# Layer 3 of a four-layer graph network: the gate multiplied on ScalarE, the sum with the rows on GpSimd, for pairs 0 to 5

**Trace summary.** One profiled execution on the slowest core, in us unless ns is written; L12 is line 12 of the kernel. 1 busy time (PEld: TensorE's weight loads), 2 busy tenths in 40 slices (PEclk: granted clock), 3 DMA queues, 4 the chain that ended last, 5 costly groups with the idle time before them and its releaser, 6 DMA issues.

```text
span 319.1 us, 4755 instructions; the slowest of 8 cores (316.6 to 319.1 us)
## 1 busy us (share of the span) xinstructions
PE 301.4 (94%) x1652; PEld 256.9 (81%) x1652; DVE 218.8 (69%) x633; ACT 125.3 (39%) x266; POOL 88.8 (28%) x95
## 2 busy tenths in 40 slices
PE   3978989999999999999999999999999999999990
PEld 2656868888878888888878888889989898999990
DVE  2536266777686767578788334487878888789885
ACT  3343031442343454544642125544323434246443
POOL 3052402112230303974471003542111312211111
PEclk9989899999999999999999999999999999999997
DMA  7987594202400400040342100000000000000113
GB/s 197 307 286 172 123 205 129 68 16 85 128 5 2 131 1 3 0 131 0 135 132 82 51 0 0 2 0 2 1 1 2 0 2 0 0 3 31 51 58 126
DMA packets 13139, 21.29 MB, mean 67 GB/s; under 512 B 2359, under 2 KB 3127, under 8 KB 13116
## 3 DMA queue, kind: packets, MB, share of 16 engines
q1 hardware_dynamic: 13104, 20.98, 22.2%
q10 hardware_dynamic: 12, 0.01, 0.0%
HBM read 18.89 MB, written 2.10 MB: 66 GB/s over the span
## 4 chain that ended last, share of the span: by engine, by line
PE 91%; DVE 3%; DMA 2%; ACT 2%; issue 1%; POOL 0%; ACTq 0%; DVEq 0%
PE bank L421 52%; PE bank L439 10%; PE bank L658 7%; PE bank L431 7%; PE bank L411 6%; PE bank L633 3%; PE bank L681 2%; DMA hop_rows<-in_L_gnn_bk_dram 2%; PE bank L448 1%; DVE blocks L1077 1%; ACT xs L837 1%; PE bank L682 1%; DVE xs L1379 0%; DVE cols L1082 0%; POOL w_hop_q_v_qk L359 0%
## 5 line engine op out<-in xcount | busy, mean ns | idle before, releaser
L1069 DVE TENSOR_TENSOR nodes<-bank,nodes 128x512 fp32r<-128x512 f32 x48 | 33.1, 691 | 48.9 <-ACT nodes L823 48.5
L823 ACT ACTIVATE nodes<-bank 128x512 fp32r<-128x512 f32 x48 | 28.6, 598 | 86.7 <-PE bank L421 72.7
L421 PE MATMUL bank<-w_hop_q_v_qk,featT 128*128 128x320 f32 (+1 forms) x264 | 49.8, 338 | 0.0
L364 POOL TENSOR_TENSOR cols<-cols 128x1 f32<-128x1 f32 x32 | 18.4, 577 | 110.2 <-DVE cols L1089 110.2
L421 PE MATMUL bank<-w_gcn_v,featT 128*128 128x512 f32 x192 | 47.7, 397 | 0.0
L421 PE MATMUL bank<-w_hop_edge_gcn,featT 128*128 128x512 f32 (+3 forms) x264 | 45.7, 323 | 0.8 <-ACT bias_hop L823 0.8
L421 PEld LDWEIGHTS bank<-w_hop_q_v_qk,featT 128*128 128x128 f32 x264 | 41.9, 188 | 3.4
L421 PEld LDWEIGHTS bank<-w_hop_edge_gcn,featT 128*128 128x128 f32 x264 | 39.0, 190 | 6.4 <-issue 1.6
L421 PEld LDWEIGHTS bank<-w_gcn_v,featT 128*128 128x128 f32 x192 | 35.6, 188 | 8.1
L837 ACT ACTIVATE xs<-xs,cols 128x512 f32<-128x512 f32 (+1 forms) x32 | 25.3, 803 | 19.2 <-DVE cols L1094 19.2
L359 POOL TENSOR_TENSOR w_hop_q_v_qk<-raw,w_hop_q_v_qk 128x512 fp32r<-128x512 f32 x12 | 15.3, 1302 | 42.9 <-ACT w_hop_q_v_qk L823 42.9
(11 more groups left out here) (143 smaller groups left out, 498.0 us busy)
## 6 DMA issues: line engine op xcount, KB each, us to landing
raw<-in_L_gnn_Wk_dram SPq DMA_DIRECT2D x12, 256.0 KB, 7.7
raw<-in_L_gnn_W_dram SPq DMA_DIRECT2D x12, 256.0 KB, 4.3
xT_raw<-in_xT_dram SPq DMA_DIRECT2D x8, 256.0 KB, 4.8
xs<-in_x_dram SPq DMA_DIRECT2D x8, 256.0 KB, 5.5
out_dram<-xs SPq DMA_DIRECT2D x7, 256.0 KB, 2.2
raw<-in_L_gnn_Wv_dram SPq DMA_DIRECT2D x4, 256.0 KB, 9.0
raw<-in_L_gnn_Wq_w_dram SPq DMA_DIRECT2D x4, 256.0 KB, 3.5
raw<-in_L_gnn_Wk_w_dram SPq DMA_DIRECT2D x4, 256.0 KB, 3.4
```

What stands on the lines that cost most here:

```text
L364: nc.gpsimd.tensor_tensor(rstd[layer][p], var_eps[layer][p], minus_half, ALU.pow) \
L421: last = mm(dst, featT[:, p % IN_FLIGHT, a, c, :], w[:, b, c, cols], start=c == 0 and i == 0, stop=stop and c == C - 1 and i == 2)
L823: return nc.scalar.activation(dst, src, ACT.Copy)
L1069: ve.tensor_tensor(dst, src, high.bitcast(F32), ALU.subtract).then_inc(done, 1)
```

**Timings so far.**

- time, median of 3 runs: 320.66 us (320.46 to 321.81)
- the profiled execution: 321.22 us, of which its slowest core's span is 319.1 us
- TensorE busy (PE): 301.4 us, 94% of the span
- VectorE busy (DVE): 218.8 us, 69%
- ScalarE busy (ACT): 125.3 us, 39%
- GpSimd busy (POOL): 88.8 us, 28%
- chain of work that ended last: PE 91%, DVE 3%, DMA 2%, ACT 2%

**Reference program.**

```python
x = _layernorm(x + _L3_gnn_ref(x, adj, L3_gnn_W_qk, L3_gnn_W_v))

def _L3_gnn_ref(x, adj_matrix, W_qk, W_v):
    q, k = jnp.split(jnp.einsum('bnd,ed->bne', x, W_qk), 2, axis=-1)   # 64 features each
    v = jnp.einsum('bnd,ed->bne', x, W_v)
    scores = jnp.einsum('bnd,bmd->bnm', q, k) * 64 ** -0.5
    w = jnp.sum(scores * adj_matrix, axis=-1, keepdims=True)
    w = jax.nn.softmax(w, axis=1)                                      # one gate for each row
    return w * v
```

**Patch.** For pairs 0 to 5 VectorE no longer does the gated sum. ScalarE multiplies the values by the gate while it copies them out of PSUM into a new tile `gated` (two buffers), and GpSimd adds that tile to the rows. TensorE may write the value banks again when ScalarE has read them. In VectorE's order the statistics of pair p move from behind the gated sum to a place behind `node_weight(p + 2)`. In GpSimd's order `inv_std(3, p - 1)` stands behind the sum of pair p. Pairs 6 and 7 are still summed on VectorE.

```diff
--- before.py
+++ after.py
@@ -114,6 +114,7 @@
         prod3 = sb("prod3", [P, 2, 2, N])
         q3 = sb("q3", [P, 2, E3])
         k3 = sb("k3", [P, 2, 2, E3], F32R)
+        gated = sb("gated", [P, 2, D])
 
         cols = sb("cols", [P, 640])
         used_cols = [0]
@@ -192,7 +193,7 @@
             x2T_mm x2T_hi x2T_lo x2_bias q2T_mm q2T_hi q2T_lo value_mm value_hi value_lo row_sum2 rowbias2 scores_mm
             scores2 exp2 attn2 inv2 probs2 probsT_mm probsT_hi probsT_lo mix_mm
             x3T_mm x3T_hi x3T_lo rest3_mm q3 k3_hi k3_lo nbr3_mm w3 diag3 w3_bc_mm value3_mm
-            max3 neg3 exp3_all exp3 inv3 gate3 norm_rest
+            max3 neg3 exp3_all exp3 inv3 gate3 gated norm_rest
         """.split()
         s = {n: sem(n) for n in names}
         s_sum, s_stats, s_moments, s_vareps, s_rstd, s_shift, s_norm = (
@@ -398,7 +399,16 @@
                     inv_std(2, p - 2)
             for p in (PAIRS - 2, PAIRS - 1):
                 inv_std(2, p)
-            for p in range(PAIRS):
+            def add_gated(p):
+
+                pool.wait_ge(s["gated"], p + 1)
+                nc.gpsimd.tensor_tensor(xs[:, p, :], gated[:, p % 2, :], xs[:, p, :], ALU.add).then_inc(s_sum[3], 1)
+
+            for p in range(PAIRS - 2):
+                add_gated(p)
+                if p > 0:
+                    inv_std(3, p - 1)
+            for p in range(PAIRS - 3, PAIRS):
                 inv_std(3, p)
 
         @block.tensor
@@ -710,7 +720,7 @@
                 elif p == 2:
                     pe.wait_ge(s["value_lo"], PAIRS)
                 else:
-                    pe.wait_ge(s_sum[3], p - 2)
+                    pe.wait_ge(s["gated"], p - 2)
                 if p == 0:
                     wait_split(pe, V3)
                     pe.wait_ge(s["qk3_lo"], 1)
@@ -738,7 +748,7 @@
                 if p < 2:
                     pe.wait_ge(s_sum[2], PAIRS - 1 + p)
                 else:
-                    pe.wait_ge(s_sum[3], p - 1)
+                    pe.wait_ge(s["gated"], p - 1)
                 rows_times(value3_ps[p % 2][:, 0:FIRST3], p, w_v3, slice(0, FIRST3), before_chunk=before_chunk) \
                     .then_inc(s["value3_mm"], 1)
 
@@ -970,6 +980,16 @@
                                      accum_out=sum3[p]).then_inc(s["exp3_all"], 1)
                 nc.scalar.activation(exp3[p], w3[p], ACT.Exp, bias=max3[p]).then_inc(s["exp3"], 1)
 
+            def gate_values(p):
+
+                act.wait_ge(s["gate3"], p + 1)
+                act.wait_ge(s["value3_mm"], p + 1)
+                wait(act, s_sum[3], p - 1)
+                for part, ps in ((slice(FIRST3, D), rest3_ps[p % 3][:, 0:REST3]),
+                                 (slice(0, FIRST3), value3_ps[p % 2][:, 0:FIRST3])):
+                    last = nc.scalar.activation(gated[:, p % 2, part], ps, ACT.Copy, scale=gate3[p])
+                last.then_inc(s["gated"], 1)
+
             y1_high(PAIRS - 2)
             trans_high(PAIRS - 1)
             node_high(0)
@@ -1039,6 +1059,8 @@
             softmax_exp(0)
             normalise(2, PAIRS - 3)
             for p in range(PAIRS):
+                if p < PAIRS - 2:
+                    gate_values(p)
                 if p + 3 < PAIRS:
                     x3T_high(p + 3)
                 if p + 2 < PAIRS:
@@ -1374,6 +1396,7 @@
             def gated_sum(p):
                 dve.wait_ge(s["gate3"], p + 1)
                 dve.wait_ge(s["value3_mm"], p + 1)
+                dve.wait_ge(s_sum[3], p)
                 for part, ps in ((slice(FIRST3, D), rest3_ps[p % 3][:, 0:REST3]),
                                  (slice(0, FIRST3), value3_ps[p % 2][:, 0:FIRST3])):
                     last = ve.scalar_tensor_tensor(out=xs[:, p, part], in0=ps, scalar=gate3[p], in1=xs[:, p, part],
@@ -1490,25 +1513,23 @@
             moments_of(2, PAIRS - 2)
             moments_of(2, PAIRS - 1)
             softmax_gate(0)
-            gated_sum(0)
             key_low(2)
             x3T_low(3)
             shift_of(2, PAIRS - 2)
             shift_of(2, PAIRS - 1)
-            statistics(3, 0)
             softmax_max(1)
             node_weight(2)
+            statistics(3, 0)
             moments_of(3, 0)
             softmax_gate(1)
             for p in range(1, PAIRS - 2):
-                gated_sum(p)
-                statistics(3, p)
                 key_low(p + 2)
                 if p + 3 < PAIRS:
                     x3T_low(p + 3)
                 shift_of(3, p - 1)
                 softmax_max(p + 1)
                 node_weight(p + 2)
+                statistics(3, p)
                 moments_of(3, p)
                 softmax_gate(p + 1)
```

**Estimate beforehand.** The prediction took TensorE to bound layer 3, at 4.38 us a pair. Four ring passes (1.7 us), entry (about 1.6) and the closing chain (0.6) add 3.9 us, for a forecast of 324.4 us, range 321.6 to 326.4.

**Effect.** The edit cost 1.9% of the run time.

| | before | after |
|---|---|---|
| time, median | 320.57 us (4 runs, 320.46 to 321.81) | 327.02 us (4 runs, 326.67 to 327.26) |
| ratio | | 1.0191, 95% interval 1.0164 to 1.0219 |
| the profiled execution | 321.22 us | 327.26 us |
| span of its slowest core | 319.1 us | 324.8 us |

The kernel is slower by 1.9%, 6.45 us in the medians. The forecast was slower, 324.4 us in a range of 321.6 to 326.4; the time lies above the range. The kernel before was timed once more beside the change, which moves its median from 320.66 to 320.57 us.

What follows compares the result with a forecast made beforehand.

Steps and rivals of the forecast that it cites:

- The gated sum taken off VectorE buys nothing by itself: Layer 3: TensorE is always busy and VectorE waits for it, so 0.88 us less VectorE work per pair gains nothing.
- A ring over GpSimd is longer than TensorE's pair: Layer 3: waits from gate through ScalarE, GpSimd and VectorE to the next gate exceed TensorE's 4.38 us per pair.
- The ring is 4.8 us: Layer 3, per pair: statistics, gated copies, GpSimd's sum and deviation, VectorE's following steps and hand-overs take 4.8 us against 4.38.
- It is passed four times, 1.7 us: Between the neighbour products of pairs 3 and 7, the longer ring is passed four times, costing 1.7 us.
- Entering it costs 1.6 us: Ring's start: late first gate, ScalarE finishing two layer 2 normalisations, turns and keys behind gated copies; about 1.6 us.
- The closing chain costs 0.6 us: At the end, pair 5's statistics stand behind the last neighbour product, costing 0.6 us.
- The way in which it might not have been slower: Ring stays under 4.38 us, TensorE stays full, relieved order gives 320.4 us; chances: faster 0.05, within 0.5% 0.13.

**Why the direction was right and the size was wrong.**

**The main cause, measured.** The change closed a ring of waits over VectorE, ScalarE and GpSimd that is 5.11 us long, where TensorE needs 4.38 us for a pair: gate, ScalarE's gated copy, GpSimd's sum, GpSimd's deviation of the pair before (which stands behind the sum in its order), VectorE's shift, maximum, neighbour product, statistics, next gate. It is an order that costs, not the work, of which at most 1.0 us is left by the interval below. With GpSimd taking the deviation before the sum and ScalarE doing the gated copy behind the keys, and all moved work left on the engine that the change gave it, the kernel took 321.88 us where the kernel before took 321.32 beside it, a ratio of 1.0014 (0.9997 to 1.0030). The change has 327.02 us and a ratio of 1.0191.

**"The gated sum taken off VectorE buys nothing by itself": right.** TensorE was busy for all 30.4 us of the stretch from 279 to 309.4 us, and VectorE waited 0.48 us for it at each pair. With both orders mended VectorE waits the same 0.48 us and a pair takes 4.39 us, and the time is no better than before.

**"A ring over GpSimd is longer than TensorE's pair": right, and it was the longer of two.** With only GpSimd's deviation moved ahead of its sum the kernel took 323.53 us (ratio 1.0091) and a pair 4.70 us, which is the second ring, over ScalarE's keys behind the gated copy. With only the gated copy moved behind the keys it took 327.73 us (1.0206) and a pair 5.13: VectorE's wait for keys fell from 1.62 to 0.21 us, and the wait for the deviation rose from 0.33 to 1.76.

**"The ring is 4.8 us": this is the step that failed.** It measured 5.11. Two legs were short. From the neighbour product to the gate's end it was 1.86 us, and the forecast had 1.74: the moved statistics lengthened it by 0.72 us, not by 0.6. From the start of the gated copies to the start of GpSimd's sum it was 0.92 us; the forecast had 0.66, taken from a plain copy of 512 columns at 0.58. The rest, sum to neighbour product, was well sized, 2.30 against 2.35. And the forecast's legs add up to 4.75 us without hand-overs, so that its three, of 0.05 us each, would have made it 4.9 and not 4.8. ScalarE's copies by shape in the kernel after, from 280 to 315 us (busy, mean ns of one):

```profile
L833 ACT ACTIVATE featT<-bank 128x512 fp32r<-128x512 f32 x6 | 3.6, 598 | 1.0 <-PE bank L421 1.0
L990 ACT ACTIVATE gated<-bank,cols 128x320 f32<-128x320 f32 x6 | 3.1, 520 | 0.0
L990 ACT ACTIVATE gated<-bank,cols 128x192 f32<-128x192 f32 x6 | 2.5, 418 | 2.4 <-DVE cols L1394 2.3
L979 ACT ACTIVATE prod<-bank,cols 128x64 f32<-128x64 f32 x7 | 2.2, 314 | 12.7 <-DVE cols L1387 12.7
...
L833 ACT ACTIVATE q<-bank 128x64 f32<-128x64 f32 x6 | 1.4, 231 | 0.0
```

64 columns take 231 ns as a plain copy and 314 where a column of values comes in as an operand, and each gated copy has the gate as such an operand. On a straight line between the plain copies of 64 and 512 columns (231 and 598 ns), an estimate, 192 and 320 columns would take 336 and 441 ns plain; with the gate they took 418 and 520, some 80 ns more each. The two gated copies together ran 0.84 us, and the hand-over to GpSimd took 0.08. The Trainium skill, "ScalarE: Activation LUTs", section "What ACT_TABLE_LOAD costs", says that each `[128,1]` pointer operand adds about 93 ns; the trace agrees, with 83 ns between the two of 64 columns (though one is an exponential and the other a copy) and the 80 ns of the estimate.

**"It is passed four times, 1.7 us": the same step, carried on.** It cost 3.32 us. Four times the 0.31 us by which the ring was short is 1.24 us. Another 0.41 is on the other side of the comparison, and also missed: the forecast took 4.38 us for each of the four pairs before, but the last had no turn left in TensorE's order and took 3.97 us (VectorE's neighbour products start at 305.53 and 309.50). The ring did not get shorter there, since the deviation kept it at 5.11.

**"Entering it costs 1.6 us": nearly right.** It was 1.36 us, counted from pair 0's neighbour product to pair 3's. With both orders mended it was 0.35 us (12.57 against 12.22), so most of the entry goes by the orders too; the parts of which the forecast made it up were not measured one by one.

**"The closing chain costs 0.6 us": nearly right.** From the last neighbour product to the end it was 0.85 us more. The move of the statistics alone, made in the kernel before, lengthened VectorE's part of that chain by 0.66 us and the time to 322.42 us, ratio 1.0030 (1.0016 to 1.0045).

Together 5.5 us, and 0.17 that the two profiled cores were already apart, make the 5.7 us of span; the interval of the ratio is 5.3 to 7.0 us. The medians differ by 6.45 us, and what makes the last 0.7 us isn't settled by the traces. Part of it may lie in the four runs of the kernel before: in two later batches that kernel took 321.32 and 321.57 us and not 320.57. The four passes alone, at their measured size, lift the forecast from 324.4 to 326.0 us, inside its range, whose upper end is 326.4; the 0.17 and the unsettled 0.7 carried the time over it. (Added to the 320.66 us of the kernel before, the forecast's 3.9 us is 324.6, a slip of no weight.)

**The way in which it might not have been slower** (the ring fits under 4.38 us and the relieved order helps) needed both orders mended, and even then gave 321.88 us and no gain.

With the statistics moved behind the next gate, and ScalarE's and GpSimd's orders as in the change, the kernel took 323.87 us (ratio 1.0089) and a pair 4.45: this ring was shortened by a leg that neither order touches. But 0.97 us were taken out of the leg and the ring shortened by 0.66, because the gated copy then waited about 0.3 us for ScalarE's normalisation of an earlier pair.

**What to carry to other kernels.**

In a software pipeline with a fixed order on each engine, follow the waits until they come back to the same instruction one pair later, and set the length of that ring against the busiest engine's time for a pair; busy shares say nothing of it, for here three engines with room to spare slowed the full one. Work handed to an idle engine joins the ring of whatever stands behind it in that engine's order, so put the small result that somebody waits for ahead of the big step (one swap on GpSimd took the loss from 1.9% to 0.9%). When sizing a ring, add every hand-over and look up the exact form of each operation, as an error of 0.3 us is paid once for each pair.

**What the runs showed of the hardware.**

GpSimd's sum kept its duration beside a working VectorE, 1.27 to 1.30 us in each kernel, as a bias sum of the same shape before (1.30). But a small VectorE instruction with both inputs in SBUF that fell into it lasted until the sum's end. In the kernel with only GpSimd's deviation moved ahead of its sum, VectorE and then GpSimd:

```profile
309.60 0.98 DVE L1116 SCALAR_TENSOR_TENSOR cols<-cols 128x1 f32<-128x1 f32 x1
```

```profile
309.28 1.29 POOL L405 TENSOR_TENSOR xs<-gated,xs 128x512 f32<-128x512 f32 x1 [0.60 <-ACT gated L990]
```

The shift of one column, 0.15 us at most other pairs, lasted 0.98 us and ended at 310.58, as the sum did at 310.57. All eight cores of that execution show it at this place, with 0.97 or 0.98 us and an end at most 0.03 us behind the sum's. The Trainium skill, "SBUF — State Buffer", section "Who interferes with whom", says that a VectorE instruction with two SBUF inputs contends with a GpSimd instruction that reads SBUF, and calls the shared port pair "an exclusive lock"; the trace agrees. In the change itself the shift waits for GpSimd's order anyway and never meets the sum in layer 3 (0.16 us), so this is no part of the 6.45 us. What it costs the kernels with a mended order was not isolated.
